# Two reorderings in a graph network kernel: the list copy among GpSimd's gathers, and TensorE's step addresses beside the scatters

## What was changed

In the score stages GpSimd's copy of the next list moves from behind the fourth gather to between the third and the fourth, in place of the memset there, and a memset stands behind the fourth gather; the scratch tile gets a fourth row. In the aggregation stages TensorE loads its step addresses at legs 0 and 4 ahead of the scatter there and not behind it.

```diff
-    c.idle = sb("idle", [32, GROUP - 1, P])
+    c.idle = sb("idle", [32, GROUP, P])
...
                         e.indirect_dma_start(gbuf[:, g, r, :], None, table,
                                              bass.IndirectOffsetOnAxis(ap=c.idx[:, g, r:r + 1], axis=0)
                                              ).then_inc(c.gathered[g].sem, 16)
-                        if r < GROUP - 1:
-                            e.memset(c.idle[:, r, :], 0.0)
-                    index(i + (g + 1) // RING, (g + 1) % RING)
+                        if r == 2:
+                            index(i + (g + 1) // RING, (g + 1) % RING)
+                        else:
+                            e.memset(c.idle[:, r if r < 2 else 2 + g % 2, :], 0.0)
...
             def half(i, h):
                 for k in range(LEGS):
+                    if k % 2 == 0:
+                        hop = hops_of(i, h, k // 2)
                     if k in PLACES:
                         scatter(i, h * PER + PLACES.index(k))
-                    if k % 2 == 0:
-                        hop = hops_of(i, h, k // 2)
                     leg(i, h, k, hop[k % 2 * LEG:(k % 2 + 1) * LEG])
```

## What the kernel has to compute

```python
edge_index = jnp.stack([src, dst])
x = _layernorm(x + _L0_gnn_ref(x, edge_index, ...))        # two GCN layers, widths 64 and 128
x = _layernorm(x + _L1_gnn_ref(x, edge_index, W, b))       # mean aggregation
x = _layernorm(x + _L2_gnn_ref(x, edge_attr_128, src, dst, ...))   # five layers
x = _layernorm(x + _L3_gnn_ref(x, edge_weight, ..., edge_index))   # two attention layers

# a layer of L2
m = jax.nn.relu(h[src] + edge_attr)
agg = jax.ops.segment_sum(m, dst, num_segments=n)

# an attention layer of L3
kj = k[src] + e
vj = v[src] + e
alpha = jnp.einsum('ehc,ehc->eh', q[dst], kj) / jnp.sqrt(jnp.asarray(C, x.dtype))
amax = jax.ops.segment_max(alpha, dst, num_segments=n)
p = jnp.exp(alpha - amax[dst])
denom = jax.ops.segment_sum(p, dst, num_segments=n)
w = p / denom[dst]
msg = (vj * w[..., None]).reshape(-1, H * C)
out = jax.ops.segment_sum(msg, dst, num_segments=n)
```

## The kernel as it stood

| what | before |
|---|---|
| time, median of 3 runs | 10727.68 us (10722.74 to 10750.22) |
| time of the profiled execution | 10737.6 us |
| its span | 10735.7 us |
| TensorE matmul busy | 7405.3 us (69%) |
| GpSimd busy | 7054.7 us (66%) |
| VectorE, ScalarE busy | 5567.9 us (52%), 4576.7 us (43%) |
| DMA, mean | 141 GB/s |
| 8250 to 8500 us (a score stage) | GpSimd 194.79 of 250 us, TensorE 157.78, granted clock 0.75 |
| 6000 to 6250 us (an aggregation stage) | GpSimd 173.13 of 250 us, TensorE 208.67, granted clock 0.94 |

### Profiler output for the unedited kernel

The page is one execution under the profiler, slowest core; times in us unless marked ns, Lnnn a source line. Parts: engine busy times, 40 slices in busy tenths (PEclk is TensorE's granted clock), DMA queues, the critical chain, the costliest instruction groups (busy, mean ns, idle before and its releaser), DMA issues. The chain is left out here.

```text
span 10735.7 us, 261796 instructions
## 1 busy us (share of the span) xinstructions
PE 7405.3 (69%) x61807; PEld 6125.1 (57%) x61808; DVE 5567.9 (52%) x14938; ACT 4576.7 (43%) x11428; POOL 7054.7 (66%) x11106
## 2 busy tenths in 40 slices
PE   5547757768867886886886887788555565555665
PEld 3535545547746775775775775676445554455554
DVE  6735543444445555545555555555445557455557
ACT  0023333333324445445445444444445565455554
POOL 2667667767767656664664764765577775677774
PEclk6568879979978998998998998899667778667677
DMA  1245533343335555564554554654355553455553
GB/s 47 76 125 154 156 103 91 92 120 111 112 89 179 181 152 161 175 181 121 179 178 134 172 179 124 182 179 142 118 147 159 158 170 113 127 154 158 159 166 106
DMA packets 1224482, 1511.26 MB, mean 141 GB/s; under 512 B 206845, under 2 KB 806433, under 8 KB 1207894
## 3 DMA queue, kind: packets, MB, share of 16 engines
q1 hardware_dynamic: 1016374, 1055.75, 31.6%
q0 software_dynamic: 207712, 450.99, 16.1%
HBM read 1276.37 MB, written 229.67 MB: 140 GB/s over the span
## 5 line engine op out<-in xcount | busy, mean ns | idle before, releaser
L1978 POOL DMA_INDIRECT rings<-rows_key,pick x2682 | 2643.2, 986 | 1000.3 <-issue 745.1
L2105 PE MATMUL wide<-bigDEF,bigC 128*128 128x128 bf16 (+2 forms) x32256 | 2099.3, 219 | 829.8 <-issue 585.6
L2000 ACT ACTIVATE rings<-iota,pairs 128x128 f32<-128x128 f32 x3576 | 1171.6, 390 | 3111.9 <-remote 1890.4
L2105 PEld LDWEIGHTS wide<-bigDEF,bigC 128*128 128x128 bf16 x32256 | 1802.9, 102 | 1157.8 <-issue 1111.7
L2216 DVE TENSOR_TENSOR bigDEF<-bigDEF,part 128x128 f32 (+1 forms) x3576 | 1016.3, 284 | 2065.9 <-remote 915.7
L1233 POOL DMA_INDIRECT bigDEF<-rows_key_value,idx x1664 | 1677.4, 1008 | 570.1 <-issue 504.5
L2070 PE MATMUL part<-rings 128*128 128x128 f32 (+1 forms) x7152 | 1156.2, 299 | 416.3 <-ACT rings L2008 147.3
L2070 PEld LDWEIGHTS part<-rings 128*128 128x128 f32 (+1 forms) x7152 | 978.4, 192 | 515.2 <-issue 458.7
L1978 POOL DMA_INDIRECT rings<-rows_hidden,pick x894 | 881.1, 986 | 335.0 <-issue 273.1
L2127 PE MATMUL lump<-bigDEF,bigC 128*128 128x256 f32 x3840 | 1029.2, 412 | 49.7 <-issue 25.3
L1343 PE MATMUL part<-bigB,rings 128*128 x3328 | 748.7, 395 | 423.8 <-DVE bigDEF L1430 251.7
(11 more groups left out here) (426 smaller groups left out, 11167.7 us busy)
## 6 DMA issues: line engine op xcount, KB each, us to landing
bigC<-sheaf_hots SPq DMA_DIRECT2D x1152, 256.0 KB
rings<-in_attr SPq DMA_DIRECT2D x2235, 64.0 KB
bigC<-sheaf_attr SPq DMA_DIRECT2D x120, 1024.0 KB
walk_value<-bigDEF SPq DMA_DIRECT2D x416, 256.0 KB
rings<-walk_value SPq DMA_DIRECT2D x416, 256.0 KB
rings<-sheaf_steps SPq DMA_DIRECT2D x192, 256.0 KB
sheaf_hots<-bigC SPq DMA_DIRECT2D x192, 256.0 KB
bigB<-sheaf_hots SPq DMA_DIRECT2D x192, 256.0 KB
```

What stands on the lines that cost most here:

```text
L1978: e.indirect_dma_start(gbuf[:, draw(n), r, 0:width], None, table, bass.IndirectOffsetOnAxis(ap=c.pick[:, draw(n), r:r + 1], axis=0)).then_ ...
L2000: e.activation(to[:, r, :], c.iota[:, :], ACT.Abs, bias=c.relL[:, bass.ds(q * BUNCH + r, 1)], scale=-1.0).then_inc(c.near.sem, 1)
L2105: last = e.matmul(to, hot, terms, start=x < LOT and x % batch == 0 and j == 2, stop=x >= MARCH - LOT, skip_group_check=True)
```

## On the chip

Slower: a run takes 2.6% more time than it did.

The changed kernel takes 11012.25 us (10988.36 to 11026.75), before 10728.13 us in the same runs: a ratio of 1.0259 (95% interval 1.0245 to 1.0272). It is slower by 284 us, where 261 us less had been forecast.

The account below looks back on a forecast made before the run. GpSimd was taken to bound the score stages, TensorE's chain being full in the aggregation stages. From 10727.7 us, 266 less for gathers, 15 back for scoring that cannot follow and 10 less for address loads gave 10467 us, between 10400 and 10550.

Parts of the forecast that it names:

- That GpSimd waited for no other engine: Score stages: of GpSimd's 570.1 us idle before gathers, 549 us is its own start delays, so it sets the pace.
- That 0.81 us would become 0.17 us: Score stages, first gather of a group: late start behind the list's copy shrinks, 0.64 us a group, 266 us over 416.
- what shortens its group shortens them: Score stages: GpSimd sets their pace, so 0.64 us less per gather group takes 266 us off the stages.
- 15 us off for groups where it could not follow: Score stages: some 15 us of the gain lost in groups where the scoring behind GpSimd cannot follow.
- The term of 266 us less: Score stages: 0.64 us saved at each group's first gather, over 416 groups.
- The address loads: Aggregation stages, legs 0 and 4: loads run while longer matmuls are queued, 0.03 us at 384 places, 10 us less.
- the strongest way to a slower kernel: Aggregation stages: loads stall TensorE 0.83 us at all 384 places, 319 us, for 10781 us; chance of slower 0.03.

## Review

### Why the prediction was wrong

The main cause: the score stages got slower because GpSimd issues its gathers faster. The gathers slow the scoring that uses their rows, and with a group issued in 5.35 us in place of 5.98 us the score stages went from 6.27 to 6.95 us a group, 284 us over 416 groups. With the removed time given back as a wait behind the fourth gather's memset, and all else as changed, the kernel took 10763.77 us, 1.0010 (1.0000 to 1.0020) of the time before.

**That GpSimd waited for no other engine was right.** The prediction added up its idle time in front of the gathers, 0.17 us three times and 0.81 us once a group, to 549 of 570.1 us. Before, VectorE waited 373.2 us for rows to land.

**That 0.81 us would become 0.17 us was right.** The gather behind the copy starts 0.16 us after it, and the next group's first gather 0.16 us after its memset. An undisturbed group takes 5.35 us, 0.63 us less, where 0.64 us was forecast.

**The step that failed: "what shortens its group shortens them", that is, a shorter group on GpSimd shortens the score stages.** The prediction took the scoring's speed as given, with 15 us off for groups where it could not follow. That GpSimd never waited shows that it was the limit at its own speed. It does not show how much faster the others can go, and beside this stream they went no faster. In two kernels that issued a group in 5.81 us in place of 5.98 us (the changed one with a wait put back and two memsets left out, and the changed one with 18 small memsets a group) the rows already lay ready, 8.7 and 8.9 us in the median from a group's last gather to its multiply against 2.2 us before, and the stages took 6.29 and 6.39 us a group. The trace before gave little warning of it. Half of its groups were multiplied within 2.2 us of their last gather; only the longest of 416 cases shows the effect plainly, a group multiplied at 8620.98 us whose last gather had ended at 8608.0 us, with TensorE's raises, begun by 8612.01 us, coming at 8620.73 and 8620.79 us. The term of 266 us less became 284 us more: GpSimd ran into its ring of four and stood 535.5 us at the copy, and the scoring did not merely keep its 6.27 us a group, it lost 0.68 us.

**That the gathers themselves slow the scoring is shown.** With one gather a group in place of four, and all work of TensorE, VectorE, ScalarE and SyncE kept, the score stages took 3.8 us a group, with none of TensorE's raises late, against 6.95 us. It is not the amount of DMA traffic: in the 500 us from 7750 us it was 148 GB/s in that run, 139 GB/s in the changed kernel and 149 GB/s before. TensorE's granted clock was higher in it (0.85 against 0.67 of full speed in these 500 us, both means over its two levels), and TensorE's matmuls of the score stages were busy for 1190 us against 1593 us, which is some 1.0 us of the 3.1 us a group. For the 284 us the clock does not count: in the 1000 us from 7700 us it was 0.69 before and 0.68 after, with 1596 and 1593 us busy in the stages. The Trainium skill, "SBUF — State Buffer", section "SBUF: two separate sides", says that engine ports and DMA ports cannot contend, and that TensorE never waits for another engine's port. No run here shows a port wait (VectorE's multiply took 683 ns with one gather and with four), so this is not contradicted; but whoever concludes from it that a stream of gathers leaves the engines' work alone is off by up to 3.1 us a group here.

**The place of the wait was the strongest other explanation, and it is out.** The copy's wait for an older group's scoring came to stand ahead of the fourth gather. With that wait put back between two groups and no time given back, the kernel took 11016.0 us, 1.0243 (1.0226 to 1.0260) of the time before.

**The address loads.** The prediction gave loading TensorE's step addresses earlier 10 us (its own 384 times 0.03 us make 11.5), and made the strongest way to a slower kernel of it, a stall of 319 us. Alone this edit gave 1.0005 (0.9995 to 1.0014): nothing in either direction. The gap in front of the legs is moved to the front of the scatters (829.8 to 728.2 us and 416.3 to 553.5 us in that run). So the kernel did end on the slower side, but not by that way.

**What stays open.** Why the gathers have this effect is not shown. TensorE's raises (the semaphore increments that let ScalarE and VectorE go on) come late while gathers are issued closely, and that is what ScalarE and VectorE stand for: in 40% of the score stages after against 14% before; but lateness alone does not give the time. With the time given back in small pieces (18 small memsets a group, pace 5.81 us) the raises were late in 50% of the stages, about as in the changed kernel (46 to 47%), and the ratio was 1.0048. Over all runs with four gathers the time follows the pace and not the lateness: 6.3 to 6.4 us a group down to a pace of 5.8 us, 6.4 at 5.73, 6.8 at 5.46, 6.95 at 5.35. Whether GpSimd's issuing or the gathers' own packets do it was not tried apart; the run with one gather takes away both. Nor is it known if TensorE computes late or only reports late: several raises within 0.12 us speak for reporting, but the trace's ends of matmuls are modelled.

### What to carry to other kernels

An engine that waits for nobody sets the pace, but that does not say how much faster its consumers can go. How long finished rows lie before they are used is worth reading, but here it gave little away: 2.2 us in the median before the change. Where a software gather stream runs beside TensorE, one run with most of the gathers left out shows whether the stream slows its consumers (here 3.8 against 6.95 us a group). It does not show the room that is left beside the whole stream; for that the pace has to be varied in small steps (here nothing was won at 5.81 us a group, and 0.68 us a group lost at 5.35 us). A small gap in such a stream can be worth its time: when its removal makes a kernel slower, put the same time back in another form and see if that alone repairs it.

### What was not expected of the hardware

- TensorE's semaphore raises came up to 14 us late in the changed kernel's score stages, and then several within 0.12 us, while those of ScalarE and VectorE that the trace holds mostly came within 0.02 us of their instruction's end.
- Two indirect DMAs of GpSimd with nothing between them started 0.30 us apart from end to start; with a small memset between them the memset follows at once and the gather 0.16 to 0.18 us behind it. A wait for GpSimd's own just finished instruction cost 0.81 us.
- Five memsets of 25 columns took 0.35 us and fourteen of 9 columns 0.65 us: they overlap, and make a poor delay.
